# Four groups of 256 tokens with two PSUM banks each, in place of two groups of 512 with four

## The edit

The 4,096 tokens are worked off in 16 groups of 256, four in flight, with two PSUM banks each. What was one [128, 512] matmul over a group's tokens is one of [128, 256], written to half a bank, and four such halves hold what four banks held. Score tiles stay one bank wide; a group has half as many. Where an operation reads or writes halves of one bank, some waits are now for both halves. The cross-attention of layer 1 takes one sequence at a time instead of two. The last expert layer's first two halves of an expert no longer wait for the expert before to be added up; the third does. Expert weights are loaded for each of 16 groups. The many semaphores are replaced by one for each engine and slot, counted on through all its stages, and the orders of the streams are new tables.

```diff
--- before.py
+++ after.py
-SLOTS = 2
-TB = 8
-T = 4
+SLOTS = 4
+TB = 4
+T = 2
+BANKS = 2
 NT = TB * SEQ
...
 class Signal:
...
-    def __init__(self, sems, each=1, uses=1, after=0):
-        self.sems, self.each, self.uses, self.after = sems, each, uses, after
+    def __init__(self, sems, places, total, after):
+        self.sems, self.places, self.total, self.after = sems, places, total, after
...
     def at(self, n, s, k=None, use=0):
-        turn = n if len(self.sems) == SLOTS else n * SLOTS + s
-        return self.after + (turn * self.uses + use) * self.each + (self.each if k is None else k)
...
+        start, count = self.places[use]
+        return self.after + n * self.total + start + (count if k is None else k)
+
+class Lane:
+    def __init__(self, sems, stages, after=0):
+        self.sems, self.after, self.total, self.places = sems, after, 0, {}
+        for name, count in stages:
+            self.places.setdefault(name, []).append((self.total, count))
+            self.total += count
+
+    def __call__(self, name):
+        return Signal(self.sems, self.places[name], self.total, self.after)
...
 ORDERS = dict(
-    sp1=(0, 2, 1, 2, 0, 2, 1, 2, 2, 2, 3, 2, 2, 2, 3, 2, 4, 2, 5, 2, 4, 2, 5, 2, 6, 1, 7, 1),
...
+    sp1=(0, 2, 1, 2, 2, 2, 3, 2, 0, 2, 1, 2, 2, 2, 3, 2, 4, 2, 5, 2, 6, 2, 4, 2, 7, 2, 5, 2, 6, 2, 7, 2, 8, 2, 9, 2,
...
+B_ACT = (("xT", 1), ("wtT", 1)) + (("tanh", 1),) * NE + (("xT", 1),) \
...
-        P = per_slot("P", [128, 4, 512])
-        PT = per_slot("PT", [128, 4, 512])
...
+        P = per_slot("P", [128, BANKS, 512])
+        PT = per_slot("PT", [128, BANKS, 512])
...
-        banks = [[ctx.enter_context(nc.psum_tensor(f"bank{s}_{k}", [128, 512], F32)) for k in range(4)]
+        banks = [[ctx.enter_context(nc.psum_tensor(f"bank{s}_{k}", [128, 512], F32)) for k in range(BANKS)]
                  for s in range(SLOTS)]
...
+        def half(s, k):
+            return banks[s][k // 2][:, NT * (k % 2):NT * (k % 2) + NT]
+
+        def expert_half(e, c):
+            return (2 * (e + 1) + c) % 4
...
+        filled, act_did, dve_did, pool_did = own("filled"), own("act_did"), own("dve_did"), own("pool_did")
+        a_ps, a_act, a_dve, a_pool = Lane(filled, A_PE), Lane(act_did, A_ACT), Lane(dve_did, A_DVE), Lane(pool_did, A_POOL)
...
-        b_mup_ps = own("b_mup_ps", 4, 8)
+        b_mup_ps = b_ps("mup_ps")
...
-                        act.wait_ge(b_mup_ps.of(s), b_mup_ps.at(n, s, c + 1, use=e))
-                        act.activation(PT[s][:, c, :], banks[s][c % 3][:, :], ACT.Gelu,
+                        act.wait_ge(b_mup_ps.of(s), b_mup_ps.at(n, s, c // 2 * 2 + 2, use=e))
+                        act.activation(PT4[s][:, c, :], half(s, expert_half(e, c)), ACT.Gelu,
                                        bias=Col("b1", NC * e + c)).then_inc(b_gelu.of(s), 1)
...
                     yield f"mup{e}"
-                    if e == 0:
-                        pe.wait_ge(b_b2.of(s), b_b2.at(n, s))
                     pe.wait_ge(w_loaded[e % 2], 32 * ((n * SLOTS + s) * (NE // 2) + e // 2 + 1))
                     for c in range(NC):
...
-                        if c == 3:
-                            pe.wait_ge(b_gelu.of(s), b_gelu.at(n, s, 1, use=e))
-                        mm(banks[s][c % 3][:, :], tile(w1r[e % 2], c), XT[s][:, :], start=True, stop=True).then_inc(b_mup_ps.of(s), 1)
+                        if c == 2:
...
+                            if e:
+                                pe.wait_ge(b_mcomb.of(s), b_mcomb.at(n, s, use=e - 1))
+                            else:
+                                pe.wait_ge(b_b2.of(s), b_b2.at(n, s))
+                        mm(half(s, expert_half(e, c)), tile(w1r[e % 2], c), XT[s][:, :], start=True, stop=True).then_inc(b_mup_ps.of(s), 1)
                     yield f"md{e}"
                     pe.wait_ge(b_gelu.of(s), b_gelu.at(n, s, use=e))
-                    if e:
-                        pe.wait_ge(b_mcomb.of(s), b_mcomb.at(n, s, use=e - 1))
                     for t in range(T):
...
                         for c in range(NC):
-                            ins = mm(tile(banks[s][3], t), tile(PT[s][:, c, :], t), w2r[e % 2][:, c, :],
+                            ins = mm(tile(half(s, expert_half(e, 0)), t), tile(PT4[s][:, c, :], t), w2r[e % 2][:, c, :],
                                      start=c == 0, stop=c == NC - 1)
```

More of the change, by code:

```diff
@@ L232, in sem, with own @@
             return ctx.enter_context(nc.semaphore(name))
[L234 to L238, removed]
+        def own(name):
+            return [sem(f"{name}{s}") for s in range(SLOTS)]
         const = sb("const", [128, NCONST])
@@ new lines, in build @@
+        a_qk_ps = a_ps("qk_ps")
+        a_vg_ps = a_ps("vg_ps")
+        a_st_ps = a_ps("st_ps")
+        a_y_ps = a_ps("y_ps")
+        a_h_ps = a_ps("h_ps")
+        a_o_ps = a_ps("o_ps")
+        a_kv_ps = a_ps("kv_ps")
+        a_x_ps = a_ps("x_ps")
+        a_q_ps = a_ps("q_ps")
+        a_s_ps = a_ps("s_ps")
+        a_p_ps = a_ps("p_ps")
+        a_r_ps = a_ps("r_ps")
+        a_rt_ps = a_ps("rt_ps")
+        a_g_ps = a_ps("g_ps")
+        a_k_pair = a_act("k_pair")
+        a_v_diag = a_act("v_diag")
@@ new lines, in build @@
+        a_tanh = a_act("tanh")
+        a_y_sq = a_act("y_sq")
+        a_hT = a_act("hT")
+        a_xT = a_act("xT")
+        a_q_pair = a_act("q_pair")
+        a_p = a_act("p")
+        a_pT = a_act("pT")
+        a_rT = a_act("rT")
+        a_g_exp = a_act("g_exp")
+        a_qk_mul = a_dve("qk_mul")
+        a_spread = a_dve("spread")
+        a_gated = a_dve("gated")
+        a_st = a_dve("st")
+        a_y_cent = a_dve("y_cent")
+        a_y_var = a_dve("y_var")
+        a_y_norm = a_dve("y_norm")
@@ L383, in build @@
+        a_h = a_dve("h")
+        a_ln_mv = a_dve("ln_mv")
+        a_x = a_dve("x")
+        a_kT = a_dve("kT")
+        a_v = a_dve("v")
+        a_q = a_dve("q")
+        a_s_sub = a_dve("s_sub")
+        a_r = a_dve("r")
+        a_g_diff = a_dve("g_diff")
+        a_g_done = a_dve("g_done")
+        a_k_sum = a_pool("k_sum")
+        a_y_rstd = a_pool("y_rstd")
+        a_y_aff = a_pool("y_aff")
+        a_ln_rstd = a_pool("ln_rstd")
+        a_x_bias = a_pool("x_bias")
         dve1, pool1 = Steps(sem("dve1")), Steps(sem("pool1"))
-        kcat = [K8[s][:, 0:1024].rearrange("p (b m) -> p b m", m=128) for s in range(SLOTS)]
@@ L394, in build @@
                for s in range(SLOTS)] for k in range(2)]
-        kf = [K8[s][:, 0:512] for s in range(SLOTS)]
-        qf = [K8[s][:, 512:1024] for s in range(SLOTS)]
+        kf = [K8[s][:, 0:256] for s in range(SLOTS)]
+        qf = [K8[s][:, 256:512] for s in range(SLOTS)]
         wts = [gs[s][:, 2, :].rearrange("p (t e) -> p t e", t=T) for s in range(SLOTS)]
@@ L470, in build @@
-        b_mdown_ps = own("b_mdown_ps", 1, 8)
-        b_mcomb = own("b_mcomb", 1, 8)
-        b_r2 = signal("b_r2")
+        b_x_ps = b_ps("x_ps")
+        b_wt_ps = b_ps("wt_ps")
+        b_share_ps = b_ps("share_ps")
+        b_up_ps = b_ps("up_ps")
+        b_down_ps = b_ps("down_ps")
+        b_proj_ps = b_ps("proj_ps")
+        b_s_ps = b_ps("s_ps")
+        b_p_ps = b_ps("p_ps")
+        b_ao_ps = b_ps("ao_ps")
+        b_out_ps = b_ps("out_ps")
+        b_cqk_ps = b_ps("cqk_ps")
+        b_cv_ps = b_ps("cv_ps")
@@ new lines, in build @@
+        b_r_ps = b_ps("r_ps")
+        b_rt_ps = b_ps("rt_ps")
+        b_o_ps = b_ps("o_ps")
+        b_fqk_ps = b_ps("fqk_ps")
+        b_fv_ps = b_ps("fv_ps")
+        b_g_ps = b_ps("g_ps")
+        b_b2_ps = b_ps("b2_ps")
+        b_mup_ps = b_ps("mup_ps")
+        b_mdown_ps = b_ps("mdown_ps")
+        b_xT = b_act("xT")
+        b_wtT = b_act("wtT")
+        b_tanh = b_act("tanh")
+        b_aq_a = b_act("aq_a")
+        b_ak = b_act("ak")
+        b_p = b_act("p")
+        b_pT = b_act("pT")
@@ new lines, in build @@
+        b_aoT = b_act("aoT")
+        b_cq = b_act("cq")
+        b_cctx = b_act("cctx")
+        b_tspread = b_act("tspread")
+        b_rT = b_act("rT")
+        b_fq = b_act("fq")
+        b_g_exp = b_act("g_exp")
+        b_gelu = b_act("gelu")
+        b_share = b_dve("share")
+        b_fh = b_dve("fh")
+        b_comb = b_dve("comb")
+        b_ln_mv = b_dve("ln_mv")
+        b_x = b_dve("x")
+        b_aq_v = b_dve("aq_v")
+        b_av = b_dve("av")
+        b_s_sub = b_dve("s_sub")
+        b_arc = b_dve("arc")
@@ new lines, in build @@
+        b_out = b_dve("out")
+        b_ck = b_dve("ck")
+        b_cv = b_dve("cv")
+        b_r = b_dve("r")
+        b_frot = b_dve("frot")
+        b_spread = b_dve("spread")
+        b_fv = b_dve("fv")
+        b_ln_x1 = b_dve("ln_x1")
+        b_g_diff = b_dve("g_diff")
+        b_g_done = b_dve("g_done")
+        b_b2 = b_dve("b2")
+        b_mcomb = b_dve("mcomb")
+        b_wts = b_pool("wts")
+        b_ln_rstd = b_pool("ln_rstd")
+        b_x_bias = b_pool("x_bias")
+        b_an = b_pool("an")
@@ L536, in _ @@
```

(152 more changed lines are left out.)

470 lines of the change are left out of this document (174 added, 296 removed), and 331 rows, old and new, of tables (act1, act2, dve1, dve2).

## The program it belongs to

```python
x = _layernorm(x + _L0_attn_ref(x, ...))                 # retention, 8 heads, group norm, gate
x = _layernorm(x + _L0_xattn_ref(ctx_2048, x, mask, ...))  # cross-attention, 8 heads, context of 64
x = _layernorm(x + _L0_ffn_ref(x, ...))   # 8 experts, top 2; experts are rerouted by which are anyone's first choice
x = _layernorm(x + _L1_attn_ref(x, ...))  # 16 heads of 64
x = _layernorm(x + _L1_xattn_ref(x, ctx_2048, ...))      # 16 heads of 8, 128 keys
x = _L1_ffn_ref(x, ...)   # attention of 16 heads of 8, layer norm, then 8 experts of width 512, dense:
    # h = gelu(einsum('bsd,edf->bsef', x1, W1) + b1); y = einsum('bsef,efd->bsed', h, W2) + b2
    # out = layernorm(x1 + einsum('bse,bsed->bsd', comb, y))
return _layernorm(x)
```

## Baseline

| | before |
|---|---|
| time, median of 3 runs | 2185.34 us (2181.11 to 2186.33) |
| profiled execution, time | 2176.25 us |
| its span on the core | 2174.5 us |
| mean granted TensorE clock | 0.919 |
| PE busy | 1895.9 us (87%), 17716 instructions |
| PE weight loads busy | 1347.6 us (62%), 17716 instructions |
| DVE busy | 1236.4 us (57%), 3227 instructions |
| ACT busy | 850.1 us (39%), 1456 instructions |
| POOL busy | 376.3 us (17%), 370 instructions |
| the chain that ended last | PE 62%, DVE 24%, ACT 6%, POOL 4%, issue 3%, DMA 1% |

### Its profile

The page is one execution under the profiler, slowest core; times in us unless marked ns, Lnnn a source line. Parts: engine busy times, 40 slices in busy tenths (PEclk is TensorE's granted clock), DMA queues, the critical chain, the costliest instruction groups (busy, mean ns, idle before and its releaser), DMA issues.

```text
span 2174.5 us, 41631 instructions
## 1 busy us (share of the span) xinstructions
PE 1895.9 (87%) x17716; PEld 1347.6 (62%) x17716; DVE 1236.4 (57%) x3227; ACT 850.1 (39%) x1456; POOL 376.3 (17%) x370
## 2 busy tenths in 40 slices
PE   5768686778899999888999998889999998899996
PEld 4647574645666766556677665556776655657764
DVE  5768687566667424675673346666542466566321
ACT  1213131223564333335643433456433334564332
POOL 5151514001111000211010102210011022111011
PEclk8878888799999899999998999999889999999998
DMA  4101010100000022100001211000002110000121
GB/s 178 40 20 49 25 45 0 40 1 1 12 11 2 21 59 60 39 6 9 9 1 30 77 41 30 11 11 1 1 22 71 55 30 11 11 1 2 39 66 41
DMA packets 82200, 64.21 MB, mean 30 GB/s; under 512 B 15960, under 2 KB 69216, under 8 KB 81760
## 3 DMA queue, kind: packets, MB, share of 16 engines
q1 hardware_dynamic: 82016, 61.56, 9.7%
HBM read 57.35 MB, written 4.19 MB: 28 GB/s over the span
## 4 chain that ended last, share of the span: by engine, by line
PE 62%; DVE 24%; ACT 6%; POOL 4%; issue 3%; DMA 1%; SPq 0%; POOLq 0%; DVEq 0%
PE bank L1658 11%; PE bank L1649 9%; DVE P L1099 4%; PE bank L1435 4%; PE bank L1547 4%; DVE gs L1098 4%; PE bank L1269 3%; PE bank L1443 3%; PE bank L1515 3%; PE bank L1598 3%; PE bank L1467 2%; DVE X L911 2%; PE bank L1460 2%; PE bank L1610 2%; PE bank L1558 2%
## 5 line engine op out<-in xcount | busy, mean ns | idle before, releaser
L1087 DVE SCALAR_TENSOR_TENSOR R<-bank,gs,R 128x128 f32<-128x128 f32 x480 | 134.9, 344 | 278.7 <-PE bank L1658 203.2
L879 ACT ACTIVATE PT<-bank,cols 128x512 f32<-128x512 f32 x256 | 175.9, 687 | 295.5 <-PE bank L1649 295.3
L1658 PEld LDWEIGHTS bank<-w2r,PT 128*128 128x128 f32 x2048 | 237.3, 192 | 59.7 <-ACT PT L879 48.2
L1658 PE MATMUL bank<-w2r,PT 128*128 128x128 f32 x2048 | 249.2, 278 | 20.0 <-ACT PT L879 20.0
L781 ACT ACTIVATE P<-P 128x512 f32<-128x512 f32 x256 | 158.6, 629 | 217.8 <-DVE P L1099 216.8
L1649 PE MATMUL bank<-XT,w1r 128*128 128x512 f32 x512 | 235.6, 598 | 1.0 <-DMA w2r<-in_w 1.0
L1098 DVE TENSOR_REDUCE gs<-bank 128x4 f32<-128x512 f32 (+1 forms) x256 | 174.7, 683 | 76.0 <-PE bank L1547 39.2
L607 POOL TENSOR_SCALAR rstd<-mv 128x4 f32<-128x4 f32 x64 | 15.0, 234 | 1161.1 <-DVE mv L903 1161.1
L1269 PE MATMUL bank<-const,P 128*128 128x128 f32 x1152 | 174.8, 290 | 21.6 <-POOL P L670 15.1
L1269 PEld LDWEIGHTS bank<-const,P 128*128 128x128 f32 x1152 | 139.6, 149 | 70.0 <-POOL P L670 23.6
L1099 DVE TENSOR_TENSOR P<-bank,gs 128x512 f32<-128x512 f32 x256 | 177.0, 691 | 8.8
(11 more groups left out here) (205 smaller groups left out, 3093.4 us busy)
## 6 DMA issues: line engine op xcount, KB each, us to landing
w1r<-in_w SPq DMA_DIRECT2D x64, 256.0 KB, 2.7
w2r<-in_w SPq DMA_DIRECT2D x64, 256.0 KB, 3.1
wb<-in_wb SPq DMA_DIRECT2D x1, 4228.0 KB, 16.8
V<-in_ctxT SPq DMA_DIRECT2D x16, 256.0 KB, 3.2
XT<-in_xT SPq DMA_DIRECT2D x8, 256.0 KB, 2.9
V<-in_mask SPq DMA_DIRECT2D x8, 256.0 KB, 4.1
X<-in_x SPq DMA_DIRECT2D x8, 256.0 KB, 4.5
x_mid<-X SPq DMA_DIRECT2D x8, 256.0 KB, 3.3
```

The source lines that it names most:

```text
L879: act.activation(PT[s][:, c, :], banks[s][c % 3][:, :], ACT.Gelu, bias=Col("b1", NC * e + c)).then_inc(b_gelu.of(s), 1)
L1658: ins = mm(tile(banks[s][3], t), tile(PT[s][:, c, :], t), w2r[e % 2][:, c, :], start=c == 0, stop=c == NC - 1)
```

## Forecast, written ahead of the run

The prediction took TensorE to bound the kernel, busy for 1895.9 of 2174.5 us. Its terms: 2185 - 50 (first phase) - 105 (second phase's idle time) - 20 (clock) + 20 (split) = 2030 us, range 1930 to 2140.

## On the chip

The kernel now needs 5.3% less time.

| | before | after |
|---|---|---|
| time, median of 4 runs each | 2185.13 us (2181.11 to 2186.33) | 2069.76 us (2066.87 to 2071.78) |
| ratio, with its 95% interval | 1 | 0.9474 (0.9457 to 0.9491) |
| span of the profiled execution | 2174.5 us | 2068.6 us |
| mean granted TensorE clock | 0.919 | 0.957 |
| PE idle (span less busy time) | 278.6 us | 173.5 us |

The granted clock has two levels in the records of both traces, 1.0 and 0.5 of the full 2.4 GHz, which is why the last row can be worked out from the mean.

The account below looks back on a forecast made before the run.

Parts of the forecast that it names:

- The idle time, the main term: Both phases: four shorter chains fill TensorE's gaps; 50 us less in the first, 105 us idle back in the second.
- The phases' border: Between the two phases: the first was taken to last 490 us and to end near 440 after the change.
- The reason given for its bound: First phase: DVE is the next limit, its work of about 345 us growing 10% to 380 us.
- A DVE operation cut in two: First phase: two DVE operations of 256 columns take some 915 ns where one of 512 took 686.
- The clock: Second phase: a TensorE clock held higher gives some 20 us.
- The split of the matmuls: About 1200 matmuls of 512 columns become 2400 of 256; 28 ns each, 34 us less a little, taken as 20 us.
- The case against the change: All 256-column matmuls cost 320 ns, adding 215 us to PE; half the idle time stays; near 2260 us; slower with 0.11.
- The loads of weights: Last experts' stretches: expert weights loaded twice as often should hide, as DMA has a 0.20 share there.

## Review

### Why the prediction came out, and which of its terms were off

**The main cause.** TensorE bounds the kernel, and what it lost before was time in which both groups' chains stood at DVE, ACT or GpSimd. With four shorter chains in flight another group's matmuls fill part of those waits: TensorE's idle time fell from 278.6 to 173.5 us, 105 of the 106 us by which the profiled executions differ. Waits that were covered are seen in the traces: that of the first phase's cross-attention for the layer norm fell from 32.4 to 10.7 us, that of layer 1's cross-attention for its earlier output from 17.0 to 1.5, that for score tiles from 15.1 to 5.9. Others stayed. Runs bear it out. With the changed kernel's instructions and simple orders (each engine takes next the stage that can start first), two, three and four groups in flight took 2738, 2400 and 2262 us, with 547, 354 and 261 us of idle time (the first two times are single ones). The kernel before with orders of the same make took 2335 us. So the rest of the change, the halved groups with it, costs some 400 us as long as two groups are in flight, and four in flight give back 475: about 3% of gain in all. The remaining 2 of the measured 5.3% hang on the orders that each kernel has; four streams leave a good order more to choose from, which is argued and was not tried apart. Nor has any run the changed waits of the last experts and of layer 1's cross-attention alone.

**The idle time, the main term: right in kind, too large.** The prediction took back 50 us in the first phase and, as two thirds of the idle time there, 105 us in the second. TensorE's idle time fell by 38 us in the first (116.5 to 78.5) and by 67 in the second (162.0 to 94.9, 41%); the phases became 31 and 75 us shorter. Of what stayed, 22.4 us are the last experts' wait for Gelu, 20.0 before. In the last 68 us, where the last experts are nearly all that is left to do, TensorE is busy for 47 in either kernel, and 10 us of the wait for Gelu lie there. The phases' border was also misread: the first phase ended at 423.6 us, not at 490, so its gain was measured against too long a phase. The reason given for its bound held: DVE's work there rose by 9.9% (301 to 331 us; 10% was forecast), and DVE is now the fuller engine of that phase, 87 us of 100. A DVE operation cut in two cost less than the forecast had it, 826 ns in place of 915.

**The clock: right, too small.** The prediction gave 20 us. Before, some 352 us of the span were at 1.2 GHz instead of 2.4, after it 178 us (from the mean granted clock, 0.919 and 0.957), and the slow matmuls that this took away are worth 57 us. Over the three runs with two, three and four groups in flight, idle 547, 354 and 261 us go with a mean clock of 0.862, 0.894 and 0.915: in these runs idle time that was filled was paid back a second time. The link is a loose one: of two stretches of 100 us of before with nearly the same work, 89.6 and 90.0 us of TensorE, one was granted 0.98 and the other 0.79. The Trainium skill ("TensorE: Matmul & The Clock Gate", Part 1: The HAM clock gate) says that the lower level is the default and that activity releases the higher one; the traces agree, with only these two levels and a clock of 1.00 in the stretch that is 98.65% busy.

**The split of the matmuls: nearly nothing by itself, but something else in its place.** The prediction put 20 us on it, from 28 ns for each pair. With the kernel before and only its 512-column matmuls cut in two, the time was 2182.3 against 2177.4 us: 5 us. In dense runs 1,024 halves took 236.8 us where 512 whole ones took 235.6. The case against the change, that every matmul of 256 columns costs 320 ns, is refuted: 231 ns each in that run, 263 in the changed kernel's last experts. What the prediction did not have is that TensorE changes from one program line to another twice as often, 2,076 times instead of 1,098. The matmuls' spacing beyond their undisturbed length, at full clock, rose by 52 us, some 38 of them at these changes. With equally simple orders it was about 92 us with two groups of 512 and about 155 with four of 256, and with the split alone it did not rise; so it comes with the four interleaved groups. What in a change of line costs this no run took apart, and it stays open.

**The table loads: not in the prediction.** With finer interleaving ACT alternates between the last experts' Gelu and other groups' exponentials, and loads its tables 118 times instead of 16, 1.283 us each. The Trainium skill ("ScalarE: Activation LUTs", Table sets: the hidden batching unit) says that functions come in sets, with exp and tanh in one and gelu in another. The run with Tanh in Gelu's place agrees: one load was left. With 117 loads and 150 us of ACT time gone it took 16 us less by the ratios and 27 by the medians. That is up to two thirds of the 40 us by which the forecast was too fast, and most of it came by the clock: TensorE's idle time fell by 8 us, its busy time by 20, at a clock of 0.965 in place of 0.957.

**The loads of weights: hidden, as said.** The expert weights are read for 16 groups instead of 8, and the DMA engines' share in a stretch of the last experts is 0.28 with TensorE busy for 98.65 of 100 us.

**The sum.** Forecast: -155 idle, -20 clock, +20 split. Measured between the first and the last matmul: -100 idle, -57 clock, +4 undisturbed length, +52 spacing at full clock, together -100 (the medians differ by 115). The idle time gave 55 us less than forecast. The clock gave 37 us more and the matmuls cost 36 us more: that these two cancel is luck. So the forecast was 40 us too fast for its idle time, above all that of the second phase.

### What to carry to other kernels

Where an engine is full on average but idle at the ends of dependent chains, count the chains in flight: halving the unit of work to have twice as many can pay even if each instruction becomes half as large, so long as the halves still run densely on the engine that bounds. Take the gain from the idle time of each phase, with less for the waits that all groups share and for the start and the end (38% of the whole came back here, 105 of 278.6 us), and add what the clock gives back. Then look at what finer interleaving alternates: table loads on ACT, changes of stream on TensorE; and compare two depths only with orders of the same make, since the order alone was worth 7 to 9% here.

### What the runs showed of the hardware that was not expected

- A matmul of 512 float32 columns cut into two of 256 costs nothing that matters when they follow each other: 235.6 us for 512 whole ones, 236.8 us for 1,024 halves, although PE's weight loads rose from 1347.6 to 1583.8 us over the kernel.
- PE's busy time was no sign of the speed in two pairs of kernels: 1895.9 and 1895.1 us at 2174.5 and 2068.6 us of span, and 1995.2 and 1994.5 us with simple orders at 2333.8 and 2255.3. In both pairs fewer slow matmuls and wider spacing at full clock cancel.
- A table load takes 1,283 ns each time. 117 of them, 150 us of an engine that is 53% busy, cost 16 to 27 us of the end.
- Idle time and the clock went together between the two kernels: 105 us less idle time with 174 us less at 1.2 GHz.
